# A Mamba-style mixer with a sorted expert layer on 8 cores: two places for the weights in use, first weights loaded earlier, an order column by transfers, paired small matmuls, last tiles finished one at a time

## Chip, cores and metric

The kernel runs as one program on the 8 cores of a Trainium2 chip (cores 0 to 3 are one die, 4 to 7 the other). The metric is device time in microseconds (us) of the slowest core.

## What is computed

Every core has 2048 tokens of 1024 values (half a sequence of 8192, with 3 tokens ahead of them for the convolution: a halo). There is no traffic between cores.

```python
h = layernorm(x)
xs, z = split(h @ W_in.T)                     # 2048 channels each
xc = silu(conv4(xs) + conv_b)                 # causal, per channel
dt = (xc @ W_x.T)[..., :32]                   # rank 32
a  = softplus(dt @ W_dt.T + b_dt)
x2 = x + layernorm(((xc * a) * silu(z)) @ W_out.T + h)
f  = layernorm(x2)
e  = argmax(f @ W_router)                     # one of 4 experts
hid = gelu(f @ W1[e] + b1[e])                 # 4096 wide
y  = affine_layernorm(hid @ Wo + bo + f)      # gamma, beta, eps 1e-12
out = x2 + layernorm(y)
```

## The kernel before

**Mix stage.** For 2 blocks of 1024 tokens by 16 groups of 128 channels (`gs` 0 to 31), PE makes xs and z (mix_group, L607), DVE the convolution (L972, L975), ACT the silus. Two steps behind, `pe_xp` (L646) multiplies a group's xc (128 channels x 1024 tokens) by 32 columns of W_x: a pair of matmuls, one for each half of the tokens, into banks 4 and 5, summed over 16 groups. DVE copies the 32 rows to `dt` (L982). `pe_dt` (L660) multiplies 32 rows of W_dt by a 512-token piece of `dt`, two units after one another; ACT makes the softplus (L1292, L1299) and DVE multiplies it into y (L991). The 64 units of `pe_dt` go in four-unit batches after gs 19, 22, 24, 27 and 29 (`BATCH`), and the remaining 44, two at a time, ahead of the halves of the output projection.

**Tile loop.** Over 16 tiles of 128 tokens (and five more passes), PE makes the output projection (L669 and the residual, L673), then for earlier tiles the transposes of f (L690), the logits (L700), and the rank of each token within its expert (L710, L714, L721). SP writes x2 and f to DRAM. POOL makes the inverse roots of the norms (L358 to L362), and issues the transfers of W1 tiles 4 to 6 at the start of the loop.

**Sorting.** The tokens are sorted by expert into 11 windows ("slots", 8 of 256 rows and 3 of 128). DVE makes the tables; POOL loads W1 tiles 0 to 3 (`wa`, L413) and gathers the rows of f in sorted order (`xg`, 19 transfers). PE transposes them (L745), DVE copies the result to `xsT` (L901).

**First expert layer.** W1 comes as 64 tiles (`w1_t`, 128 x 2048: one k-half `g % 2` of 128 hidden rows `m = g // 2` for all four experts). Tiles 0 to 3 (hidden rows 0 and 1) are read straight from `wa` (`pe_first_row`, L759). For g = 4 to 63 each tile lands in one of three buffers `wq`; for each slot `s` of 11, DVE copies the 512 columns of the slot's expert into the slot's part of `wc` (`dve_weights`, L1096), and `pe_expert` runs four matmuls on them (L774). ACT applies the gelu to a slot once both k-halves are in (L1318), one hidden row `m` of 11 gelus. A **row** below is two tiles g, so 88 matmuls and 11 gelus. The copy of (g, s) waits until PE has done (g-1, s), as `wc` has one place for a slot:

```python
                v.wait_ge(S["f1_pe"], f1_at(g - 1, s))
            v.tensor_copy(wc[:, 512 * s:512 * (s + 1)], wq[r][:, bass.ds(e, 512)]).then_inc(S["wc_ve"], 1)
```

**Order row.** Six steps ahead of even g from 4 to 14 (`pe_order`) make the list of tokens that turns the order back. Steps 0 to 4 give the list on one partition (`row`; L731 and ACT's L1307). Step 5 turns it into 16 columns of 128 partitions (`idxc`): 16 float32 matmuls of one partition and one column (L735), and a scaling by DVE. The column is read by the indirect transfers of the last stage.

**Second expert layer and end.** PE multiplies the 32 hidden rows of `h` by Wo (L562 for tiles 0 to 7, L576 for 8 to 11, L587 one tile at a time for 12 to 15), DVE adds f and bo out of the banks (`dve_evac`, L1135). A tile is finished in a pipeline over steps f: DVE mean (L938), ACT square and root (L1250, L1252, L1254), DVE gamma (L945) and beta (L946) with the second mean (L948), ACT again square and root, ACT normalizes (L1265, L1266), DVE adds x2 (L955), POOL writes the rows to their places (`y_out`, L463). Step f makes the mean of tile f, gamma and beta of f-1 and the sum of f-2.

The functions that the change touches, with the line numbers of the profile:

Of the kernel before, what the change touches and what calls it, by code (L numbers as in the profile page):

```python
# [15 lines left out]
TOK = 2048  # L16
# [21 lines left out]
def pack_weights(inp):  # L38
# [6 lines left out]
    d["w_x_t"] = C(f["L0_attn_W_x"][:32].T.reshape(16, 128, 32).transpose(1, 0, 2))  # L45
    d["w_dt_t"] = C(f["L0_attn_W_dt"].T.reshape(32, 2048))
# [32 lines left out]
    "w_x_t": [128, 16, 32], "w_dt_t": [32, 2048], "b_dt_p": [128, 16], "w_out_t": [128, 16, 1024],  # L79
# [11 lines left out]
    "lg_pe", "oh_ve", "rk_pe", "pos_ve", "inv_pe", "inv_ve", "ix_pe", "or_pe", "or_act", "oc_pe", "ord_ve",  # L91
# [27 lines left out]
def build():  # L119
    nc = bacc.Bacc("TRN2", target_bir_lowering=False)  # L120
    dr = {k: nc.dram_tensor(k, s, F32, kind="ExternalInput").ap() for k, s in DRAM_IN.items()}
    y_out = nc.dram_tensor("y_out", [TOK, D], F32, kind="ExternalOutput").ap()
    ln2_tok = nc.dram_tensor("ln2_tok", [TOK, D], BF16).ap()
# [33 lines left out]
    sb("b1w", [128, NWIN * 32], F32, offs["conv_w"])  # L157
    assert offs["wrt"] - offs["conv_w"] >= NWIN * 128
# [5 lines left out]
    sb("wdt", [32, 2048], BF16, R4)  # L164
# [8 lines left out]
    sb("wc", [128, NWIN * 512], BF16, R1 + 12288)  # L173
# [25 lines left out]
    sb("dt", [32, 2048], BF16, R3 + 118944)  # L199
    sb("h", [128, H_COLS], BF16, R3)  # L200
    for i in range(4):
        sb(f"wa{i}", [128, 2048], BF16, R3 + 16384 + 4096 * i)
    for i in range(16):
        sb(f"xg{i}", [128, 1024], BF16, R3 + 65536 + 2048 * i)
    sb("row", [128, TOK + WIN], F32, R3 + 81920)
# [79 lines left out]
    with contextlib.ExitStack() as es:  # L285
# [22 lines left out]
        def sp(s):  # L308
# [37 lines left out]
        def pool(g):  # L346
# [29 lines left out]
            for i in range(9):  # L376
# [25 lines left out]
            for n in range(4, 7):  # L402
# [9 lines left out]
            for n in range(4):  # L412
# [930 lines left out]
```

## Time and profile before

| what | value |
| --- | --- |
| time, median of 3 runs | 1040.6 us (1039.74 to 1042.42) |
| the profiled execution's own time | 1040.47 us |
| its span (slowest core, 3) | 1038.7 us |
| spans of die 0 / die 1 (medians of 4 cores) | 1037.7 / 1021.6 us |
| PE busy | 940.4 us, 91% |
| DVE, ACT, POOL busy | 614.3, 501.3, 223.1 us |
| moved by DMA | 134.14 MB in 51938 packets |

The span is the time from the first to the last instruction of a core. The page shows core 3; other cores are named where they are read. "Idle before" an instruction is time in which its engine waited, and the name behind the arrow is what ended it.

### The profile page before, as it was taken

The numbers are of one execution on the slowest core, as the hardware profiler recorded it, in microseconds if no ns is written. First come the engines' busy times: TensorE is split into PE (matmuls) and PEld (weight loads), VectorE is DVE, ScalarE is ACT, GpSimd is POOL, SyncE is SP. The second block draws the span as 40 slices with busy tenths as digits, with TensorE's granted clock in tenths as the row PEclk, the third lists the DMA queues.
The fourth block names the chain that finished last, engine by engine and source line by source line (L and its number), as shares of the span: only waits on it lengthen the run. The fifth ranks groups of instructions, "written<-read, shape, count | busy, mean of one in ns | idle before, by whom it ended". The sixth has DMA issues, their size and how long they took to land.

```text
span 1038.7 us, 18474 instructions; the slowest of 8 cores (1015.7 to 1038.7 us)
## 1 busy us (share of the span) xinstructions
PE 940.4 (91%) x6405; PEld 549.2 (53%) x6405; DVE 614.3 (59%) x1683; ACT 501.3 (48%) x942; POOL 223.1 (21%) x385
## 2 busy tenths in 40 slices
PE   2799999899999999932999999999999999999991
PEld 1344444334334445522888888888886444444440
DVE  4598677578766888781544555555552320256963
ACT  4465444477776764220355455555554000064863
POOL 4232211111102222226001111111114111134531
PEclk9899999899999999965899999999999999999996
DMA  9666556465524445867067577777778968987551
GB/s 229 154 136 140 73 71 111 71 103 82 91 36 128 125 129 160 136 131 214 12 102 120 86 123 123 118 115 118 123 121 142 272 88 119 171 196 251 182 196 68
DMA packets 51938, 134.14 MB, mean 129 GB/s; under 512 B 5923, under 2 KB 14371, under 8 KB 51846
## 3 DMA queue, kind: packets, MB, share of 16 engines
q0 software_dynamic: 41472, 101.84, 53.6%
q1 hardware_dynamic: 10374, 31.12, 10.7%
q8 instruction: 52, 0.85, 0.3%
q14 instruction: 40, 0.33, 0.1%
HBM read 179.44 MB, written 20.98 MB: 193 GB/s over the span
## 4 chain that ended last, share of the span: by engine, by line
PE 84%; DVE 7%; issue 3%; another core or an unknown queue 2%; ACT 2%; DMA 1%; POOL 1%; DVEq 0%; SPq 0%; ACTq 0%; POOLq 0%
PE ps L774 23%; PE ps L607 21%; PE ps L562 11%; PE ps L669 10%; PE ps L587 5%; PE ps L576 5%; PE ps L759 2%; DVE wc L1096 2%; PE ps L660 2%; PE ps L646 1%; DVE acc L975 1%; DMA x<-x_loc 1%; PE ps L745 1%; PE ps L690 1%
## 5 line engine op out<-in xcount | busy, mean ns | idle before, releaser
L774 PE MATMUL ps<-xsT,wc 128*128 128x256 bf16 (+1 forms) x2640 | 263.1, 259 | 3.7 <-ACT h L1318 0.3
L774 PEld LDWEIGHTS ps<-xsT,wc 128*128 128x128 bf16 x2640 | 223.6, 98 | 42.9 <-DVE wc L1096 12.3
L607 PE MATMUL ps<-lnT,win 128*128 128x512 bf16 (+1 forms) x1152 | 237.1, 362 | 5.4 <-issue 3.7
L1318 ACT ACTIVATE h<-ps,b1w 128x256 f32 (+1 forms) x352 | 157.3, 447 | 162.7 <-PE ps L774 104.8
L1096 DVE COPY wc<-wq 128x512 bf16 x660 | 154.3, 289 | 121.3 <-PE ps L774 115.3
L607 PEld LDWEIGHTS ps<-lnT,win 128*128 128x128 bf16 x1152 | 102.1, 99 | 137.6 <-issue 27.6
L975 DVE SCALAR_TENSOR_TENSOR acc<-xs,conv_w,acc 128x512 f32<-128x512 bf16 x192 | 129.8, 744 | 0.0
L669 PE MATMUL ps<-wout,y 128*128 128x512 bf16 x512 | 116.0, 379 | 0.0
L562 PE MATMUL ps<-wq,h 128*128 128x512 bf16 x512 | 110.7, 379 | 1.7 <-ACT h L1318 1.7
L1250 ACT ACTIVATE junk<-Y,fsc 128x1024 bf16<-128x1024 f32 x32 | 36.5, 1140 | 148.1 <-DVE fsc L938 141.4
L469 POOL DMA_DIRECT2D wq<-w_t x60 | 31.8, 530 | 280.7 <-DVE wc L1096 252.5
L562 PEld LDWEIGHTS ps<-wq,h 128*128 128x128 bf16 x512 | 50.0, 98 | 62.0 <-issue 1.8
L669 PEld LDWEIGHTS ps<-wout,y 128*128 128x128 bf16 x512 | 47.7, 98 | 62.0 <-issue 9.1
L1135 DVE SCALAR_TENSOR_TENSOR Y<-ps,Y 128x512 f32<-128x512 f32 x32 | 21.9, 690 | 84.3 <-PE ps L562 71.0
L370 POOL DMA_DIRECT2D win<-w_in_t x64 | 35.4, 553 | 166.6 <-PE ps L607 166.5
L972 DVE TENSOR_SCALAR acc<-xs,conv_w 128x512 f32<-128x512 bf16 x64 | 30.4, 487 | 51.8 <-ACT xs L1285 51.7
L1285 ACT CAST xs<-ps 128x512 bf16<-128x512 f32 x64 | 37.3, 590 | 46.6 <-PE ps L607 46.6
L587 PE MATMUL ps<-h 128*128 128x512 bf16 x256 | 55.4, 379 | 0.0
L576 PE MATMUL ps<-h 128*128 128x512 bf16 x256 | 55.4, 379 | 0.0
L1292 ACT ACTIVATE ps<-ps,b_dt 128x512 f32<-128x512 f32 x64 | 39.7, 660 | 16.4 <-PE ps L660 16.4
L1192 ACT ACTIVATE sz<-ps 128x512 bf16<-128x512 f32 x64 | 37.1, 594 | 21.2 <-PE ps L607 20.0
L358 POOL TENSOR_SCALAR ve<-mv 128x1 f32<-128x1 f32 (+1 forms) x49 | 11.8, 240 | 148.0 <-DVE mv L801 147.8
(171 smaller groups left out, 932.2 us busy)
## 6 DMA issues: line engine op xcount, KB each, us to landing
wq<-w_t POOLq DMA_DIRECT2D x60, 512.0 KB, 5.6
x<-x_loc SPq DMA_DIRECT2D x32, 512.0 KB, 5.7
win<-w_in_t POOLq DMA_DIRECT2D x64, 256.0 KB, 4.3
x_tok<-x SPq DMA_DIRECT2D x16, 512.5 KB, 8.3
wq<-wo_t POOLq DMA_DIRECT2D x16, 512.0 KB, 7.5
h<-wo_t POOLq DMA_DIRECT2D x7, 1024.0 KB, 12.1
wout<-w_out_t POOLq DMA_DIRECT2D x8, 512.0 KB, 7.1
ln_tok<-ln SPq DMA_DIRECT2D x16, 256.0 KB, 3.2
```

The lines of the kernel that those rows point to most:

```text
L562: ins = t.matmul(PS[j][:], h[:, a:a + 128], wq[i][:, 512 * k:512 * (k + 1)], start=(m == 0), stop=(m == 31), skip_group_check=True)
L576: ins = t.matmul(PS[b][:], h[:, c:c + 128], h[:, wc:wc + 512], start=(m == 0), stop=(m == 31), skip_group_check=True)
L587: ins = t.matmul(PS[b][:], h[:, c:c + 128], h[:, wc:wc + 512], start=(m == 0), stop=(m == 31))
L607: ins = t.matmul(PS[q % 4][:, 0:n], win[slot][:, 128 * k:128 * (k + 1)], lnT[:, k, c0:c0 + n], start=(k == 0), stop=(k == 7))
L669: t.matmul(PS[bank][:], yv[:, k, 128 * it:128 * (it + 1)], wout[:, k, 512 * half:512 * (half + 1)], start=(k == 0), stop=False, skip_group ...
L774: ins = t.matmul(ps_slot(s), wc[:, 512 * s + 128 * k:512 * s + 128 * (k + 1)], xs_slot(s)[:, 4 * kh + k, :], start=(kh == 0 and k == 0 and ...
L975: v.scalar_tensor_tensor(o, src, wcol, o, ALU.mult, ALU.add).then_inc(S["cv_ve" if tap == 3 else "cv_tap"], 1)
L1096: v.tensor_copy(wc[:, 512 * s:512 * (s + 1)], wq[r][:, bass.ds(e, 512)]).then_inc(S["wc_ve"], 1)
L1192: s.activation(sz[gs % 2][:, 512 * j:512 * (j + 1)], PS[q % 4][:], AF.Silu).then_inc(S["mix_act"], 1)
L1285: s.copy(dst[:, 4 + 512 * j:4 + 512 * (j + 1)], PS[q % 4][:]).then_inc(S["mix_act"], 1)
L1292: s.activation(ps[:], ps[:], AF.Exp, bias=T["b_dt"][:, n % 16:n % 16 + 1]).then_inc(S["ex_act"], 1)
L1318: s.activation(h[:, bass.ds(v + hrow(m), width(w))], ps, AF.Gelu, bias=T["b1w"][:, 32 * w + m:32 * w + m + 1]).then_inc(S["g_act"], 1)
```

## The change

Its parts, by the names above:

1. **Two places for a slot's weights.** Odd g use `wc`; even g use new buffers `wd`, `we` and a twelfth piece of `wc` (`wc_place`). The copy of (g, s) waits for PE's (g-2, s).
2. **First weights in the tile loop.** W1 tiles 2 to 6 are issued at the start of the tile loop, tiles 0 and 1 behind two more waits. In `h` the places of the hidden rows and of Wo shift, and `beta` is loaded with `bo` and `gamma` after the first expert layer.
3. **Order column by transfers.** `row` holds int32; SP writes it to DRAM and reads it back as a column.
4. **Pairs of small matmuls.** W_x is doubled to 64 columns and W_dt stacked four times on 128 partitions. The two matmuls of a pair use different columns (L646) or different row groups (L660) of PE's array.
5. **Start of the second layer.** Its first banks are taken in the order 6, 4, 5, 7, 0 to 3, and bank 6 waits for the order row alone. Each group of Wo rows that goes into `h` is issued one step earlier.
6. **Last tiles singly.** DVE finishes tiles 12 to 15 one after another; the normalization of ACT becomes a subtraction of DVE and part of the last sum.

```diff
@@ part 4
-                ins = t.matmul(PS[4 + j][0:32, :], T["wx"][:, 32 * s16:32 * s16 + 32],
+                ins = t.matmul(PS[4 + j][64 * j:64 * j + 64, :], T["wx"][:, 64 * s16:64 * s16 + 64],
                                xc[gs % 3][:, 512 * j:512 * (j + 1)], start=(s16 == 0), stop=(s16 == 15),
                                skip_group_check=True)
...
-            t.matmul(dt_buf(u)[0][:], T["wdt"][:, 128 * c:128 * (c + 1)], T["dt"][:, 512 * blk:512 * (blk + 1)],
-                     start=True, stop=True).then_inc(S["sp_pe"], 1)
+            r = 64 * (blk % 2) + 32 * (c % 2)
+            t.matmul(dt_buf(u)[0][:], T["wdt"][r:r + 32, 128 * c:128 * (c + 1)],
+                     T["dt"][r:r + 32, 512 * (blk // 2):512 * (blk // 2 + 1)], start=True, stop=True,
+                     tile_position=(r, 0)).then_inc(S["sp_pe"], 1)
...
@@ part 1
+        if g % 2:
+            return wc[:, 512 * s:512 * (s + 1)]
+        if s < 6:
+            return T["wd"][:, 512 * s:512 * (s + 1)]
+        return T["we"][:, 512 * (s - 6):512 * (s - 5)] if s < 10 else wc[:, 512 * 11:512 * 12]
...
             if g >= 5:
-                v.wait_ge(S["f1_pe"], f1_at(g - 1, s))
+                v.wait_ge(S["f1_pe"], f1_at(g - 2, s) if g >= 6 else 2 * NWIN)
@@ part 2
             g.wait_ge(S["pz_ve"], 32)
             g.wait_ge(S["xc_act"], 32)
-            for n in range(4, 7):
+            for n in range(2, 7):
+                load_w1(g, n)
+            g.wait_ge(S["xp_pe"], 32)
+            g.wait_ge(S["ya_ve"], 20)
+            for n in range(2):
                 load_w1(g, n)
...
-            for n in range(4):
-                g.dma_start(out=wa[n][:], in_=dr["w1_t"][n]).then_inc(WA[n], 16)
@@ part 3
-            s.wait_ge(S["sp_pe"], 64)
+            s.wait_ge(S["or_act"], 5)
+            s.dma_start(out=order, in_=T["row"][0:1, 0:TOK]).then_inc(S["ord_out"], 16)
+            s.wait_ge(S["ord_out"], 16)
+            s.dma_start(out=T["idxc"][:], in_=order[0].rearrange("(t p) -> p t", p=128),
+                        allow_slow_non_contiguous=True).then_inc(S["ord_in"], 16)
+            s.wait_ge(S["f1_pe"], f1_at(63, 10))
             s.dma_start(out=T["beta"][:], in_=dr["bgb_t"][2]).then_inc(S["beta"], 16)
...
-                if g % 2 == 0 and g <= 14:
+                if g % 2 == 0 and g <= 12:
                     pe_order(t, g // 2 - 2)
...
-                    v.tensor_scalar(T["idxc"][:], PS[6][:, 0:16], -2.0, None, ALU.mult).then_inc(S["ord_ve"], 1)
...
                 if m == 19:
-                    s.wait_ge(S["oc_pe"], 1)
+                    s.wait_ge(S["ord_out"], 16)
@@ part 5
-                    if c == 0 and j == 6:
-                        t.wait_ge(S["ord_ve"], 1)
-                    elif c == 0:
-                        s = min(j, 6)
-                        t.wait_ge(S["g_act"], NWIN * 31 + (s + 8 if s < 4 else s + 1))
+                    if c == 0:
+                        t.wait_ge(S["or_act"] if j == 0 else S["g_act"], 5 if j == 0 else NWIN * 31 + j + 4)
@@ part 6, DVE
+            for t in range(12, NT):
+                z, x2, k = Y[t - 12], T[f"x2g{t % 5}"], 8 * t
...
+                v.wait_ge(YS[t - 12], 32)
+                v.wait_ge(S["fin1_ve"], t + 1)
+                after(v.scalar_tensor_tensor(z[:], Y[t - 8][:], fsc[:, k:k + 1], T["gamma"][:], ALU.add, ALU.mult))
+                v.wait_ge(S["rs1_act"], t + 1)
+                after(v.scalar_tensor_tensor(z[:], z[:], fsc[:, k + 2:k + 3], T["beta"][:], ALU.mult, ALU.add,
+                                             accum_out=fsc[:, k + 3:k + 4]))
+                after(v.tensor_scalar(fsc[:, k + 4:k + 5], fsc[:, k + 3:k + 4], -1.0 / D, None, ALU.mult))
+                v.tensor_scalar(z[:], z[:], fsc[:, k + 4:k + 5], None, ALU.add).then_inc(S["fin2_ve"], 1)
+                v.wait_ge(GG[t % 5], 16 * (t // 5 + 1))
+                after(v.tensor_scalar(x2[:, 0:D], x2[:, 0:D], x2[:, D:D + 1], None, ALU.add))
+                v.wait_ge(S["nrm2_act"], t + 1)
+                v.scalar_tensor_tensor(z[:], z[:], fsc[:, k + 6:k + 7], x2[:, 0:D], ALU.mult, ALU.add
+                                       ).then_inc(S["res_ve"], 1)
```

How the instructions stand on their engines, at three places. First, PE at the end of hidden row 6 and the start of row 7 in the first expert layer, before (`xsT_132` is the tokens, `wc_108` the weights in use, `ps` the banks, `row_176` the order row):

```order
L774 MATMUL ps2<-xsT_132,wc_108 128x128 x4
L774 MATMUL ps3<-xsT_132,wc_108 128x128 x4
L735 MATMUL ps6<-negh_59,row_176 128x1 x16
L774 MATMUL ps4<-xsT_132,wc_108 128x256 x4
L774 MATMUL ps5<-xsT_132,wc_108 128x256 x4
L774 MATMUL ps7<-xsT_132,wc_108 128x256 x4
```

The same place with the change (`xsT_133` the tokens; `wd_108`, `we_109` and `wc_107` the places of weights):

```order
L786 MATMUL ps2<-xsT_133,wc_107 128x128 x4
L786 MATMUL ps3<-xsT_133,wc_107 128x128 x4
L786 MATMUL ps4<-xsT_133,wd_108 128x256 x4
L786 MATMUL ps5<-xsT_133,wd_108 128x256 x4
L786 MATMUL ps7<-xsT_133,we_109 128x256 x4
```

The 16 one-column matmuls between the rows are gone, and row 7 reads other buffers than row 6 did in its second half.

Second, POOL's queue at the start of the tile loop, before (with what each waits for):

```order
L399 DMA wout<-w_out_t 128x2048
L469 DMA wq_102<-w_t 128x2048 [waits xc_act,pz_ve]
L469 DMA wq_103<-w_t 128x2048
L469 DMA wq_104<-w_t 128x2048
L358 TENSOR_SCALAR ve<-mv 128x1 [waits bn1_ve,x2]
```

and with the change:

```order
L414 DMA wout<-w_out_t 128x2048
L488 DMA wa_159<-w_t 128x2048 [waits xc_act,pz_ve]
L488 DMA wa_161<-w_t 128x2048
L488 DMA wq_101<-w_t 128x2048
L488 DMA wq_102<-w_t 128x2048
L488 DMA wq_103<-w_t 128x2048
L488 DMA wa_158<-w_t 128x2048 [waits ya_ve,xp_pe]
L488 DMA wa_160<-w_t 128x2048
L373 TENSOR_SCALAR ve<-mv 128x1 [waits bn1_ve,x2]
```

The four `wa` transfers, which stood behind the last tile's inverse roots, now stand ahead of the first tile's.

Third, the last rows of DVE, before (two tiles, interleaved; `fsc` holds a tile's means and roots):

```order
L945 SCALAR_TENSOR_TENSOR Y_140<-Y_140,fsc,gamma 128x1024 [waits rs1_act]
L946 SCALAR_TENSOR_TENSOR Y_140,fsc<-Y_140,fsc,beta 128x1024 [waits chain_ve]
L948 TENSOR_SCALAR fsc<-fsc 128x1 [waits chain_ve]
L955 SCALAR_TENSOR_TENSOR Y_139<-Y_139,x2g_112 128x1024 [waits nrm2_act,gg3]
L945 SCALAR_TENSOR_TENSOR Y_141<-Y_141,fsc,gamma 128x1024 [waits rs1_act]
L946 SCALAR_TENSOR_TENSOR Y_141,fsc<-Y_141,fsc,beta 128x1024 [waits chain_ve]
L948 TENSOR_SCALAR fsc<-fsc 128x1 [waits chain_ve]
L955 SCALAR_TENSOR_TENSOR Y_140<-Y_140,x2g_113 128x1024 [waits nrm2_act,gg4]
L955 SCALAR_TENSOR_TENSOR Y_141<-Y_141,x2g_109 128x1024 [waits nrm2_act,gg0]
```

and with the change (the last tile whole):

```order
L1162 SCALAR_TENSOR_TENSOR Y_142,sums<-ps,Y_142 128x512 [waits yb_ve,fa_pe] x2
L984 TENSOR_SCALAR fsc<-sums 128x1 [waits ev_ve]
L969 SCALAR_TENSOR_TENSOR Y_138<-Y_142,fsc,gamma 128x1024 [waits fin1_ve,ys3]
L971 SCALAR_TENSOR_TENSOR Y_138,fsc<-Y_138,fsc,beta 128x1024 [waits rs1_act,chain_ve]
L973 TENSOR_SCALAR fsc<-fsc 128x1 [waits chain_ve]
L974 TENSOR_SCALAR Y_138<-Y_138,fsc 128x1024 [waits chain_ve]
L976 TENSOR_SCALAR x2g_110<-x2g_110 128x1024 [waits gg0]
L978 SCALAR_TENSOR_TENSOR Y_138<-Y_138,fsc,x2g_110 128x1024 [waits nrm2_act,chain_ve]
```

No instruction of tile 14 stands between those of tile 15, and gamma writes to another buffer than it reads, which adds the wait `ys3`.

## Rows read from the trace of the kernel before

**Rows 1.** Spans and granted clock of two cores

```profile
core 3: 1038.7 us, clock 0.957
core 4: 1022.5 us, clock 0.965
```

**Rows 2.** Expert layer: busy of PE, PEld, DVE, ACT, POOL, clock, DMA share

```profile
521.50:795.50 274.00, 268.93 (x2688) 229.25 (x2689) 151.48 (x650) 149.33 (x338) 33.27 (x61) 0.99 0.71 115
```

**Rows 3.** Chain that ended last, mix stage: start, duration (us), what

```profile
200.02 0.53 PE ps L660 x2
200.55 0.54 PE ps L646 x2
...
209.27 0.10 issue
...
285.80 0.71 ACT ps L1292 x2
```

**Rows 4.** The same chain, tile loop

```profile
374.23 0.61 PE ps L690 x8
...
383.78 0.61 PE ps L690 x8
```

**Rows 5.** Chain of core 3, gather

```profile
475.49 6.09 another core or an unknown queue
...
482.30 11.73 another core or an unknown queue
```

**Rows 6.** Chain of core 4, gather

```profile
468.73 6.41 DMA xg<-ln_tok,idxw
```

**Rows 7.** Chain of core 3, first expert layer

```profile
521.48 8.49 PE ps L774 x88
...
565.38 4.91 PE ps L735 x32
570.29 10.45 PE ps L774 x88
...
582.39 7.19 PE ps L774 x76
...
591.23 7.19 PE ps L774 x76
```

**Rows 8.** Timeline, a row's start: start, duration, instruction, count, idle before

```profile
623.16 2.74 DVE L1096 COPY wc<-wq 128x512 bf16 x11 [0.77 <-PE ps L774]
...
624.65 0.48 ACT L1318 ACTIVATE h<-ps,b1w 128x256 f32 x1 [0.19 <-PE ps L774]
625.24 0.34 PEld L774 LDWEIGHTS ps<-xsT,wc 128*128 128x128 bf16 x4 [0.16 <-DVE wc L1096]
625.31 0.47 ACT L1318 ACTIVATE h<-ps,b1w 128x256 f32 x1 [0.19 <-ACT h L1318]
```

**Rows 9.** Costliest groups (page): busy, mean ns, idle before and its releaser

```profile
L774 PEld LDWEIGHTS ps<-xsT,wc 128*128 128x128 bf16 x2640 | 223.6, 98 | 42.9 <-DVE wc L1096 12.3
...
L562 PE MATMUL ps<-wq,h 128*128 128x512 bf16 x512 | 110.7, 379 | 1.7 <-ACT h L1318 1.7
```

**Rows 10.** Timeline of the end

```profile
1016.68 0.69 DVE L1135 SCALAR_TENSOR_TENSOR Y<-ps,Y 128x512 f32<-128x512 f32 x1 [6.21 <-PE ps L587]
...
1017.66 1.15 ACT L1250 ACTIVATE junk<-Y,fsc 128x1024 bf16<-128x1024 f32 x1 [7.70 <-DVE fsc L938]
...
1018.86 1.28 DVE L946 SCALAR_TENSOR_TENSOR Y<-Y,fsc,beta 128x1024 f32<-128x1024 f32 x1
...
1019.26 0.20 ACT L1254 ACTIVATE fsc<-fsc 128x1 f32<-128x1 f32 x1
...
1027.80 1.28 DVE L955 SCALAR_TENSOR_TENSOR Y<-Y,x2g 128x1024 f32<-128x1024 f32 x1 [2.33 <-ACT Y L1266]
1029.36 0.96 POOL L463 DMA_INDIRECT y_out<-Y,idxc  x1 [2.63 <-DMA y_out<-Y,idxc]
```

**Rows 11.** DMA queue of POOL (page): packets, MB, share of 16 engines

```profile
q0 software_dynamic: 41472, 101.84, 53.6%
```

More of the change, by code:

```diff
@@ L198, in build @@
         sb(f"lnb{i}", [128, 1024], BF16, R3 + 118944 + 2048 * i)
-    sb("dt", [32, 2048], BF16, R3 + 118944)
+    sb("wx", [128, 1024], BF16, R3 + 127136)
+    sb("dt", [128, 1024], BF16, R3 + 118944)
     sb("h", [128, H_COLS], BF16, R3)
-    for i in range(4):
-        sb(f"wa{i}", [128, 2048], BF16, R3 + 16384 + 4096 * i)
+    for i in range(2):
+        sb(f"wa{i}", [128, 2048], BF16, R3 + 120992 + 4096 * i)
+        sb(f"wa{2 + i}", [128, 2048], BF16, R1 + 12288 + 4096 * i)
     for i in range(16):
         sb(f"xg{i}", [128, 1024], BF16, R3 + 65536 + 2048 * i)
-    sb("row", [128, TOK + WIN], F32, R3 + 81920)
+    sb("row", [128, TOK + WIN], I32, R3 + 81920)
     lnT = T["lnT"][:].rearrange("p (k w) -> p k w", w=LW)
@@ L585, in pe @@
                         c = hrow(m) + 128 * tile
-                        wc = hslot(m) + 512 * half
-                        ins = t.matmul(PS[b][:], h[:, c:c + 128], h[:, wc:wc + 512],
+                        wc = hrow(m) + 512 * half
+                        ins = t.matmul(out_bank(b)[:], h[:, c:c + 128], h[:, wc:wc + 512],
                                        start=(m == 0), stop=(m == 31))
@@ L727, in pe_order @@
                 t.wait_ge(S["or_act"], r)
-            if r < 5:
-                for c in range(4 * r, min(4 * r + 4, NCH)):
-                    j = 128 * (c - 4 * r)
-                    ins = t.matmul(PS[6][0:1, j:j + 128], T["sel"][:, c:c + 1], T["inv"][:], start=True, stop=True)
-                ins.then_inc(S["or_pe"], 1)
-            else:
-                for i in range(NT):
-                    ins = t.matmul(PS[6][:, i:i + 1], T["row"][0:1, 128 * i:128 * (i + 1)], T["negh"][0:1, 0:1],
-                                   start=True, stop=True)
-                ins.then_inc(S["oc_pe"], 1)
+            for c in range(4 * r, min(4 * r + 4, NCH)):
+                j = 128 * (c - 4 * r)
+                ins = t.matmul(PS[6][0:1, j:j + 128], T["sel"][:, c:c + 1], T["inv"][:], start=True, stop=True)
+            ins.then_inc(S["or_pe"], 1)
         def pe_win_transpose(t, s):
@@ L923, in dve @@
             v.wait_ge(S["beta"], 16)
-            for f in range(NT + 3):
+            for f in range(14):
                 if f == 7:
@@ L1249, in final_rstd @@
                 k = 8 * tile + c
-                after(s.activation(T["junk"][:], Y[tile % 8][:], AF.Square, bias=fsc[:, k:k + 1],
-                                   accum_out=fsc[:, k + 1:k + 2]))
+                if tile >= 12 and c == 4:
+                    after(s.activation(T["junk"][:], Y[tile - 12][:], AF.Square, accum_out=fsc[:, k + 1:k + 2]))
+                else:
+                    after(s.activation(T["junk"][:], Y[tile % 8][:], AF.Square, bias=fsc[:, k:k + 1],
+                                       accum_out=fsc[:, k + 1:k + 2]))
                 after(s.activation(fsc[:, k + 2:k + 3], fsc[:, k + 1:k + 2], AF.Ln, scale=1.0 / D,
@@ L1254, in final_rstd @@
                 return s.activation(fsc[:, k + 2:k + 3], fsc[:, k + 2:k + 3], AF.Exp, scale=-0.5)
-            for f in range(NT + 1):
-                if f < NT:
+            for f in range(13):
+                if f < 12:
                     s.wait_ge(S["fin1_ve"], f + 1)
@@ L1267, in act @@
                                  bias=fsc[:, k + 7:k + 8]).then_inc(S["nrm2_act"], 1)
+            for tile in range(12, NT):
+                s.wait_ge(S["fin1_ve"], tile + 1)
+                final_rstd(tile, 0, 0).then_inc(S["rs1_act"], 1)
+                s.wait_ge(S["fin2_ve"], tile + 1)
+                final_rstd(tile, 4, 1).then_inc(S["nrm2_act"], 1)
         def act_xs(s, gs, after):
```

116 lines of the change are left out of this document (59 added, 57 removed).

## The prediction

> **What bounds the kernel now.** I read the spans of the cores first: core 3, on die 0, sets the time at 1038.7 us, while core 4 on die 1 ends at 1022.5 [rows 1]. So there are two things to predict: what the change does to any core, and what it does to the 16 us by which die 0 is later. The profiled execution took 1040.47, its span 1038.7, so 1.8 us lie outside the span; the median of the runs shown, 1040.6, is within 0.2 of it, and I sum against 1040.5. A measurement of this kernel can tell about 0.3% (3 us) from no change.
>
> Then the chain of waits, stage by stage. Most of it is PE; in the expert layer PE is busy 268.93 of 274.00 us at granted clock 0.99 [rows 2]. What shortens PE's own work, or the few pieces of the chain that are not PE, shortens the kernel; DVE, ACT and POOL have room in most stages. The pieces not of PE are the gather (two waits of 6.09 and 11.73 us on die 0 [rows 5], absent on core 4), a string of ACT and DVE work from 285.80 on [rows 3], and the end after the last evacuation, 22 us.
>
> **The change part by part.**
>
> Pairs of small matmuls. A matmul of 512 columns takes 110.7/512 = 0.216 us [rows 9]. A pair stands in the chain with 0.53 or 0.54 [rows 3], which is twice that and 0.10 for the change of shape. If the two run side by side, a pair costs 0.31 and 0.22 is saved; if not, nothing. The trace has no such pair, so 0 and 0.22 are the bounds; I take 0.22, as the two now share neither columns (L646) nor rows (L660) of the array. What it is worth depends on cover. There are 32 pairs of each kind. Up to 285.80, 28 pairs of L646 and 5 first pairs of L660 batches have run; in the four batches before, PE resumes 0.10 after ACT's softplus chain let it go (209.27 is one of the four [rows 3]), so the pairs just ahead of that (4 of L646, 4 of L660) only lengthen PE's wait. That leaves 24 + 5 pairs, 29 x 0.22 = 6.4. From 285.80 to the start of the output projection ACT and DVE set the time, so nothing is saved. In the tile loop the first four tiles have 8 pairs that count, 1.8; later the loop repeats every 9.55 us (374.23 to 383.78 [rows 4]), a round through DVE's ranks and ACT that PE only waits on, so the other 14 pairs give nothing. The doubled output of L646 costs nothing (a matmul's time goes by its columns of data, and the weight load lies beside it), and neither does the larger `wdt` transfer, which lands long before its use.
>
> The Trainium skill ("TensorE: Matmul & The Clock Gate", Part 3, Packing small matmuls) says that matmuls in different row or column groups run at the same time, starting some 4 ns apart; no run here shows it yet. By it the sum stands as above. Against the change speaks the skill's "TensorEngine Tiling (Array Packing)", Key Properties: changing the tiling mode drains the engine. The 0.10 per pair may be that drain, paid before as well; were each pair now to pay it a second time, 29 + 8 pairs would give back 3.7 us, 1024.1.
>
> Order column. In row 7, 4.91 us of L735 and 10.45 for its 88 matmuls at a lower clock make 15.36; a row takes 591.23 - 582.39 = 8.84 [rows 7]. Gain 6.5. SP's two transfers are not waited for until hidden row 19 (ACT, for the write) and the second layer (POOL, for the column), some 100 and 210 us later, and on SP's queue only `beta`, `bo` and `gamma` stand behind them. The DVE scaling is off the chain.
>
> Two places for weights. The page puts 12.3 us of idle time of weight loads to DVE's copies [rows 9]. The timeline denies it: DVE's eleven copies run one after another from 623.16 to 625.90, 0.25 each and well ahead of PE's slots, while the loads of PE at 625.24 come 0.11 after the end of the gelu of 624.65 (625.13), and the next gelu follows 0.66 later, at 625.31 [rows 8]. PE waits there for banks, at ACT's pace, and copies made earlier don't change that. Taken at 0. Were it the copies, a row would come down from 8.84 to the 8.49 of 521.48 [rows 7]: 0.35 x 25 rows, with some longer ones about 10 us. Both ends kept.
>
> First weights in the tile loop. POOL's queue takes four more transfers ahead of tile 0's roots, the last two after waits that end before the loop needs those roots: 0. At the gather they take 2 MB, with `beta` 2.5 MB, out of the stretch in which core 4 waits 6.41 us for its first `xg` [rows 6]. By how much that wait shrinks no row says; between 1 and 2 us I take 1.5, on a core without the die 0 waits. On core 3 those waits end at 494.03 = 482.30 + 11.73 [rows 5] whatever PE has done by then, so I count 0.
>
> Start of the second layer. PE waits 1.7 us for the last gelus [rows 9]. Bank 6 needs the order row only and the next banks one gelu more each, at 0.66 a gelu against 0.86 for four matmuls: gain 1.7. The loads of Wo a step earlier lie beside PE: 0.
>
> Last tiles singly. Before: evacuation at 1016.68, last sum from 1027.80 to 1029.08, transfer at 1029.36 [rows 10]. The new chain from the same rows: evacuation, mean and start of the square, 0.98 (to 1017.66); square, logarithm and exponential to 1019.46, 1.80; beta with its sum 1.36; second mean 0.15; subtraction (no row; between 0.64 and 1.28, half and all of L946's, 0.9 taken); square to exponential without waits 1.84; last sum 1.28. That is 8.3, and 0.4 for the steps between engines, 0.1 each as from evacuation to square: 8.7, so the sum ends at 1025.4 against 1029.1. The addition of x2 lies beside the second square. Gain 3.7 (3.3 to 4.0, by the subtraction's ends). The new wait `ys3` is for tile 11's rows, written long before. ACT's work shrinks.
>
> Sum on core 3: 6.4 + 1.8 + 6.5 + 1.7 + 3.7 = 20.1, so 1040.5 - 20.1 = 1020.4.
>
> **The rivals.**
>
> (a) My forecast: the die 0 waits of 6.09 and 11.73 stay. 1020.4. For it: they are on all four cores of one die, their releaser isn't on the core, and nothing in the change speaks of it.
>
> (b) The die 0 waits go with the 2.5 MB that no longer load beside the gathers. Then cores like core 4 set the time: 1022.5 + 1.8 - 20.1 - 1.5 = 1002.7. For it: the waits lie just where these loads and the gathers meet. Against: core 4 does the same at the same time without them.
>
> (c) The pairs do not run side by side: 8.2 less gain, 1028.6.
>
> (d) Copies did bound the rows: 10 more gain, 1010.4.
>
> (e) Slower. The order column comes as 2048 pieces of 4 bytes. If such a piece holds an engine as long as an average one of POOL's queue, 0.536 x 16 x 1038.7/41472 = 0.215 us [rows 11], they take 2048 x 0.215/16 = 27.5 us of all 16 engines beside a stage that uses 0.71 of them [rows 2]; with W1 tiles behind them PE stands still for most of that: 1020.4 + 27.5 = 1047.9. It decides against the change from (20.1 + 3) x 16/2048 = 0.18 us a piece. Against: 4 bytes are far less than the 2.4 KB of that average packet, so the price is an upper end, and 0.29 of the engines is free.
>
> The Trainium skill ("DMA: Bandwidth & Descriptors", Rules for kernel authors) says that a non-contiguous last dimension is lowered to one descriptor per element, which is what makes 2048 pieces here; no row shows such a transfer.
>
> (f) The change does not do what it says in a part (another wait brings the 6.5 or the 3.7 back as another wait): 1024 to 1027.
>
> **How the numbers follow.** Chances: (a) 0.42, (b) 0.31, (c) 0.10, (d) 0.06, (f) 0.05, (e) 0.06. The likeliest gives 1020.4. Its own range is 1016 to 1024. The range of 1000 to 1029 takes in (b) with 2.7 us for its own sum, (c), (d) and (f); it leaves out (e) and the tails of (b) and (c), under 0.2. Faster by over 0.3% are all but (e) and a little of (f): 0.92; slower by over 0.3% is most of (e), 0.05; within 0.3%, 0.03.
>
> **What would show it.** In the changed profile: L646 and L660 pairs in the chain at 0.31 instead of 0.53; no one-column matmuls and 8.8 us for row 7; rows of the expert layer still at 8.84, with loads 0.11 behind gelus (d would give 8.5); PE going from the expert layer to the second layer without a gap; 8.7 us from the last evacuation's start to the last sum; and on die 0 a wait in DVE's copies of `xsT` that ends as a whole die (a) or is gone (b). What would prove me wrong: W1 tiles landing late after the order column (e), a longer tile period of the projection, or a wait for `wa`.

## The result and the profile after

The changed kernel takes 1027.2 us (median of 4 runs) against 1040.4 for the kernel before beside it: ratio 0.987, 95% interval 0.9857 to 0.9884. The profiled execution took 1027.27 with a span of 1025.2. That is 13.2 us less; 20.1 were forecast. The kernel is faster, and the time lies in the stated range of 1000 to 1029, but a third of the gain is missing: it lies outside the 1016 to 1024 that the forecast (a) gave for itself, and just above (f)'s 1027. One of the four runs took 1095.1 us, with granted clocks of 0.88 to 0.91 on die 0, and the ratio leaves it out.

Spans of the cores after, to be read beside [rows 1]:

```profile
core 3: 1025.2 us, clock 0.957
core 4: 1005.8 us, clock 0.967
...
die 0 (median of its cores): 1021.5 us, clock 0.958
die 1 (median of its cores): 1005.4 us, clock 0.967
```

Both dies gained 16 us in the median, and the 16 us between them stayed. Core 3 gained 13.5, its die's mean 15.6 (1037.6 to 1022.0, by the table): cores of one kernel differ by some us in the mix stage, and the slowest counts.

The stages tell more. The table is worked out from first and last starts of a few lines on each core, and gives the mean of a die's four cores. On core 3 after, two of these lines are:

```profile
L687 PE MATMUL ps<-wout,y x512: 376/379/390, 292.9 to 437.7; 128*128 128x512 bf16 x171
...
L603 PE MATMUL ps<-h x256: 379/379/379, 947.3 to 1002.4; 128*128 128x512 bf16 x128
```

"Gather" runs from the last matmul of the projection to the first of the expert layer (L774, now L786), "expert" from there to the second layer's first (L562, now L578), "output" to PE's last (L587, now L603), "lag" to the last evacuation (L1135, now L1162), "finish" to POOL's last issue, and the landing of that takes 9.3 everywhere.

| kernel, die | to end of projection | gather | expert | output | lag | finish |
| --- | --- | --- | --- | --- | --- | --- |
| before, die 0 | 443.3 | 77.2 | 273.9 | 220.7 | 0.4 | 12.7 |
| before, die 1 | 443.7 | 60.4 | 273.0 | 220.8 | 0.4 | 12.7 |
| after, die 0 | 435.6 | 77.2 | 265.5 | 220.7 | 5.0 | 8.6 |
| after, die 1 | 435.8 | 60.2 | 265.6 | 220.8 | 5.0 | 8.6 |

So the first 8 us and the 8 us of the expert layer came nearly as forecast, the gather gave nothing on either die, and the end gave 4.1 in "finish" and took 4.6 in "lag".

**Pairs.** The chain in the mix stage on core 4, to be read beside [rows 3]: a pair of L646 (now L662) takes 0.34 instead of 0.54, and the groups repeat every 7.55 us.

```profile
129.99 0.34 PE ps L662 x2
...
137.54 0.34 PE ps L662 x2
```

A pair of L660 (now L677), 0.53 before, takes 0.32 just ahead of a pair of L662 and in the tile loop, and 0.41 between full-width matmuls. Core 3:

```profile
220.94 0.32 PE ps L677 x2
...
225.16 0.41 PE ps L677 x2
```

**Expert layer.** The chain at rows 7 and 8 of core 3, beside [rows 7]: there are no one-column matmuls, and a row takes 570.33 - 561.48 = 8.85 as before. In the timeline, weight loads follow gelus at ACT's pace of 0.66 as in [rows 8]: 604.34, 605.00.

```profile
561.48 7.63 PE ps L786 x80
...
570.33 7.63 PE ps L786 x80
```

```profile
603.75 0.48 ACT L1353 ACTIVATE h<-ps,b1w 128x256 f32 x1 [0.19 <-PE ps L786]
...
604.34 0.35 PEld L786 LDWEIGHTS ps<-xsT,wd 128*128 128x128 bf16 x4 [0.16 <-DVE wc L1123]
604.41 0.47 ACT L1353 ACTIVATE h<-ps,b1w 128x256 f32 x1 [0.19 <-ACT h L1353]
...
605.00 0.34 PEld L786 LDWEIGHTS ps<-xsT,we 128*128 128x128 bf16 x4 [0.32 <-DVE wd L1123]
```

The profile still names DVE's copies as the releaser, though they now have twice the room: the load begins 0.11 behind the end of a gelu (603.75 + 0.48 = 604.23).

The start of the last row and of the second layer on core 3, before and after, part the stage in two:

```profile
786.63 4.77 PE ps L774 x48
...
795.47 4.69 PE ps L562 x21
```

```profile
774.58 7.18 PE ps L786 x76
781.75 13.38 PE ps L578 x62
```

From the first row (521.48 before [rows 7], 515.90 after) to the last it is 265.15 before and 258.68 after, 6.5 us less; from there to the second layer 8.84 and 7.17, 1.7 us less.

**Gather.** The chain of core 3, beside [rows 5]: the waits before DVE's copies of `xsT` are there, 14.65 and 3.00 ahead of the third and the fourth copy instead of 6.09 and 11.73 ahead of the second and the third. Core 4 has none.

```profile
470.84 14.65 issue
...
486.18 3.00 another core or an unknown queue
```

What is late there can be read from two engines. DVE's third copy waits for PE's third group of transposes; POOL's last gather waits for the same count of the same semaphore. In the timelines of PE, DVE and POOL on core 3 (PE's row holds the second and the third group):

```profile
466.82 2.13 PE L757 MATMUL ps<-id_bf,xg 128*128 128x128 bf16 x16 [0.73 <-issue]
...
485.49 0.69 DVE L913 COPY xsT<-ps 128x1024 bf16<-128x1024 bf16 x1 [14.65 <-issue]
...
485.72 0.94 POOL L437 DMA_INDIRECT xg<-ln_tok,idxw  x1 [2.51 <-issue]
```

PE has ended the third group at 468.95 and goes on to the fourth at 470.98; both other engines go on 16.5 us behind that end, 0.23 us after one another (494.05 and 494.28 before). So it is not DVE, and not one transfer that lands late: PE's count reaches both late. The data of the gathers move meanwhile, at 171 to 266 GB/s; of the 40 slices of 455 to 500 us, 1.125 us each, the fifteenth (470.75) to the twenty-seventh (485.4) are the wait:

```profile
GB/s 0 0 0 0 0 0 0 157 131 229 215 237 208 229 204 171 200 175 204 266 226 222 233 215 226 226 219 4 55 178 0 0 0 0 0 15 0 0 0 0
```

**The end.** The timeline of DVE and POOL on core 3, beside [rows 10]: the first evacuation of tiles 12, 13, 14 and 15, the second of tile 15, and POOL's last transfer. The first two rows are the first evacuations of tiles 12 and 13 before.

```profile
986.18 0.68 DVE L1135 SCALAR_TENSOR_TENSOR Y<-ps,Y 128x512 f32<-128x512 f32 x1
...
992.71 0.68 DVE L1135 SCALAR_TENSOR_TENSOR Y<-ps,Y 128x512 f32<-128x512 f32 x1
```

```profile
979.90 0.69 DVE L1162 SCALAR_TENSOR_TENSOR Y<-ps,Y 128x512 f32<-128x512 f32 x1
...
988.72 0.69 DVE L1162 SCALAR_TENSOR_TENSOR Y<-ps,Y 128x512 f32<-128x512 f32 x1
...
997.91 0.68 DVE L1162 SCALAR_TENSOR_TENSOR Y<-ps,Y 128x512 f32<-128x512 f32 x1
...
1006.74 0.68 DVE L1162 SCALAR_TENSOR_TENSOR Y<-ps,Y 128x512 f32<-128x512 f32 x1
...
1007.35 0.69 DVE L1162 SCALAR_TENSOR_TENSOR Y<-ps,Y 128x512 f32<-128x512 f32 x1
...
1015.92 0.96 POOL L481 DMA_INDIRECT y_out<-Y,idxc  x1 [7.85 <-DVE Y L978]
```

None of the evacuations shows an idle time ahead of it: DVE comes late to each. PE runs the four tiles from 947.3 to 1002.8, 13.9 us each, so tile 12 was ready at 961.2 and waited 18.7 us for DVE. From there DVE needs 8.8 to 9.2 us a tile, 1.7 to 2.1 of them idle, waiting for ACT, and it hasn't caught up when tile 15 is ready. From the last evacuation to POOL's issue it is 8.57 (12.68 before).

### The profile page after: what moved, and what is told of

It reads as the page before. It is cut to its first block, busy times and chain, and to the rows that moved or that the text cites. A ratio compares the mean times of both kernels' runs of the same rounds, so it can differ in the third digit from the quotient of the medians.

```text
span 1025.2 us, 18420 instructions; the slowest of 8 cores (1004.1 to 1025.2 us)
## 1 busy us (share of the span) xinstructions
PE 922.6 (90%) x6373; PEld 542.9 (53%) x6373; DVE 646.1 (63%) x1690; ACT 495.2 (48%) x934; POOL 221.7 (22%) x385
## 4 chain that ended last, share of the span: by engine, by line
PE 80%; DVE 6%; issue 5%; ACT 5%; DMA 1%; POOL 1%; another core or an unknown queue 0%; DVEq 0%; SPq 0%; POOLq 0%; ACTq 0%
PE ps L786 24%; PE ps L623 22%; PE ps L578 11%; PE ps L687 10%; PE ps L592 5%; PE ps L771 2%; ACT junk L1280 1%; PE ps L677 1%; DMA x<-x_loc 1%; DVE acc L1002 1%; PE ps L757 1%; PE ps L662 1%; ACT Y L1296 1%; PE ps L708 1%; PE ps L614 1%
## 5 line engine op out<-in xcount | busy, mean ns | idle before, releaser
L786 PE MATMUL ps<-xsT,wc 128*128 128x256 bf16 (+1 forms) x1440 | 136.5, 255 | 0.0
L786 PEld LDWEIGHTS ps<-xsT,wc 128*128 128x128 bf16 x1440 | 123.2, 98 | 11.6
L1123 DVE COPY wc<-wq 128x512 bf16 x360 | 99.7, 298 | 35.3 <-PE ps L786 7.9
L578 PE MATMUL ps<-wq,h 128*128 128x512 bf16 x512 | 110.7, 379 | 0.0
L786 PE MATMUL ps<-xsT,wd 128*128 128x256 bf16 x720 | 105.0, 272 | 2.3 <-ACT h L1353 0.5
L1280 ACT ACTIVATE junk<-Y,fsc 128x1024 bf16<-128x1024 f32 x28 | 31.9, 1139 | 143.7 <-DVE fsc L984 140.0
L578 PEld LDWEIGHTS ps<-wq,h 128*128 128x128 bf16 x512 | 50.1, 98 | 60.2
L1123 DVE COPY wd<-wq 128x512 bf16 x180 | 52.8, 294 | 33.7 <-PE ps L786 19.0
L786 PEld LDWEIGHTS ps<-xsT,wd 128*128 128x128 bf16 x720 | 62.6, 97 | 19.6 <-DVE wd L1123 7.6
L1162 DVE SCALAR_TENSOR_TENSOR Y<-ps,Y 128x512 f32<-128x512 f32 x32 | 21.5, 689 | 69.7 <-PE ps L578 69.1
L786 PE MATMUL ps<-xsT,we 128*128 128x256 bf16 (+1 forms) x480 | 59.1, 245 | 1.6
L592 PE MATMUL ps<-h 128*128 128x512 bf16 x256 | 55.4, 379 | 0.0
```

The costliest lines, as they stand in the source:

```text
L578: ins = t.matmul(out_bank(j)[:], h[:, a:a + 128], wq[i][:, 512 * k:512 * (k + 1)], start=(m == 0), stop=(m == 31), skip_group_check=True)
L592: ins = t.matmul(out_bank(b)[:], h[:, c:c + 128], h[:, wc:wc + 512], start=(m == 0), stop=(m == 31), skip_group_check=True)
L786: ins = t.matmul(ps_slot(s), wc_place(g, s)[:, 128 * k:128 * (k + 1)], xs_slot(s)[:, 4 * kh + k, :], start=(kh == 0 and k == 0 and s < 7), ...
L1123: v.tensor_copy(wc_place(g, s), wq[r][:, bass.ds(e, 512)]).then_inc(S["wc_ve"], 1)
L1280: after(s.activation(T["junk"][:], Y[tile % 8][:], AF.Square, bias=fsc[:, k:k + 1], accum_out=fsc[:, k + 1:k + 2]))
```

## The experiments

The times of the kernels are compared with the kernel before run beside each (1040.0 to 1041.3), and by stages. In the experiments' profiles it is die 1 that waits in the gather stage, and die 0 that doesn't; I call them the waiting and the free die. The experiments ran on three chips.

**Tile 15 alone singly** (`tail15`)

```diff
-            for t in range(12, NT):
+            for t in range(15, NT):
                 z, x2, k = Y[t - 12], T[f"x2g{t % 5}"], 8 * t
```

with the pipeline of steps, ACT's loop and POOL's buffers running to tile 14.

> The changed kernel, but only tile 15 is finished singly; tiles 12 to 14 stay in the pipeline of steps. In the changed kernel the evacuation of tile 12 began at 979.90 and each single tile took DVE 8.82 us, so tile 15's began at 1006.74, 3.97 us after PE's last matmul (1002.77). Theory A (DVE's backlog, not PE, sets the end): the last evacuation follows PE's last matmul within 0.2 us, and the time is 3.9 us less than the changed kernel's, 1023.3. Theory B (the wait for the last transfers, or ACT, sets the end whatever DVE does): within 1 us of the changed kernel's 1027.2.

1021.6 us, ratio 0.981 (0.9797 to 0.9822). Theory A. The lag is 0.4 again and the finish stays 8.6. Core 5, the end:

```profile
999.43 0.68 DVE L1166 SCALAR_TENSOR_TENSOR Y<-ps,Y 128x512 f32<-128x512 f32 x1
...
1000.92 0.69 DVE L1166 SCALAR_TENSOR_TENSOR Y<-ps,Y 128x512 f32<-128x512 f32 x1 [0.80 <-PE ps L603]
...
1009.49 0.96 POOL L481 DMA_INDIRECT y_out<-Y,idxc  x1 [8.73 <-DVE Y L982]
```

The last evacuation waits for PE now. The stages give 4.6 us, and so does the difference that counts, from the second evacuation; the expectation's 3.97 went by the first one. The medians of the runs differ by 5.6.

**Pairs on the same part of the array, with 128 columns** (`pairs_apart`), with W_x stacked four times to fill them

```diff
-                ins = t.matmul(PS[4 + j][64 * j:64 * j + 64, :], T["wx"][:, 64 * s16:64 * s16 + 64],
+                ins = t.matmul(PS[4 + j][:], T["wx"][:, 128 * s16:128 * s16 + 128],
...
-            r = 64 * (blk % 2) + 32 * (c % 2)
+            r = 64 * (blk % 2)
```

> The changed kernel with the small matmuls of a pair on the same part of the array again: W_x stacked to 128 columns so that both matmuls of L646 use all columns, and the two of L660 on the same 32 rows. Nothing else moves. Theory A (the pairs' overlap gave the 4.9 us up to the projection and 1.4 in the tile loop): pairs at 0.53 in the chain, projection starting at 305.6, 6.3 us more than the changed kernel, 1033.5. Theory B (the overlap gave nothing on the chain, something else in the mix stage did): 1027.2. By the prediction's sizes it would be 8.2 more, 1035.4.

1032.0 us, ratio 0.9901 (0.9886 to 0.9916): between the two. The projection ends at 440.0 (after 435.7, before 443.5). The chain shows why: the period in the mix stage is 7.54, as with overlap.

```profile
122.36 7.11 PE ps L623 x40
129.46 0.43 PE ps L662 x2
129.90 7.11 PE ps L623 x40
```

Two full-width matmuls take 0.43, exactly 2 x 0.216, and the 40 matmuls between them 7.11 instead of 7.21. There is no change of shape left, which had cost 0.10 on each side. What the run loses comes later: in the mean of the cores the first pair of L677 starts at 195.3 (195.0 in the changed kernel), the projection at 292.6 (290.5), and it ends at 440.0 (435.7). So the 4.3 us lie where the pairs of L677 stand, which no longer overlap. This was no clean undoing of both, so another was made.

**Pairs on the same part of the array, shapes kept** (`pairs_same`)

```diff
-                ins = t.matmul(PS[4 + j][64 * j:64 * j + 64, :], T["wx"][:, 64 * s16:64 * s16 + 64],
+                ins = t.matmul(PS[4 + j][0:64, :], T["wx"][:, 64 * s16:64 * s16 + 64],
...
-            r = 64 * (blk % 2) + 32 * (c % 2)
+            r = 64 * (blk % 2)
...
-                v.tensor_copy(T["dt"][64 * j:64 * j + 64, 512 * hh:512 * (hh + 1)], PS[4 + j][64 * j:64 * j + 64, :]
+                v.tensor_copy(T["dt"][64 * j:64 * j + 64, 512 * hh:512 * (hh + 1)], PS[4 + j][0:64, :]
```

> The changed kernel with the pairs undone without a change of shape: both matmuls of L646 write banks 4 and 5 at columns 0 to 63, both of L660 use the same 32 rows. The earlier undoing had 128 columns in L646, whose period in the mix stage stayed at 7.54 us, as in the changed kernel: it took away the two changes of shape, 0.10 each, instead of one matmul. Theory A (the overlap of a pair saves 0.20 in L646 and 0.12 in L660): period 7.75 in the mix stage, undisturbed die 6 us above the changed kernel's 1005.4, time about 1033. Theory B (overlap is not what saves, the wider weights are): period 7.55, 1027.2.

1036.5 us, ratio 0.9947 (0.993 to 0.9963). Theory A, by the period; the time is 3.5 above the 1033 expected. The 0.12 for L660 in the expectation goes by the 0.41 alone.

```profile
130.71 0.55 PE ps L662 x2
131.26 7.21 PE ps L623 x40
138.47 0.55 PE ps L662 x2
```

The period is 7.76, and the projection ends at 443.3, where it did before. So overlap is worth 443.3 - 435.7 = 7.6 us. The time is 9.3 above the changed kernel's. On the waiting die the gather took 81.0 instead of 77.2 (80.5 in `pairs_apart`), on the free die 61.0 instead of 60.2; why a later start makes that wait longer is not shown.

**One place** (`one_place`)

```diff
-                v.wait_ge(S["f1_pe"], f1_at(g - 2, s) if g >= 6 else 2 * NWIN)
+                v.wait_ge(S["f1_pe"], f1_at(g - 1, s))
```

> The changed kernel, but DVE's copy of a slot's weights waits for PE's tile g-1 again, in the places of the change. Theory A (rows start at the pace of ACT's gelus, 0.66 us each, so earlier copies are worth nothing): 1027.2, rows at 8.84. Theory B (two places paid for something that the row period hides): up to 10 us more.

1029.9 us in the median and 1024.5 at the least, ratio 0.9876 (0.9853 to 0.9898), an interval that takes in the changed kernel's 0.987. The expert stage takes 265.5 us, to 0.1 that of the changed kernel. Theory A: two places are worth nothing.

**Order column by PE** (`order_by_pe`): part 3 undone, with L735's matmuls and DVE's scaling of the kernel before.

> The changed kernel with the order column made by PE's 16 one-column matmuls ahead of row 7 and DVE's scaling again, and no transfers for it; the second layer's bank 6 then waits for the column. Theory A: row 7 takes 15.4 us instead of 8.84, 6.5 us more on every core (undisturbed die 1011.9, time about 1033.7). Theory B (the column's cost overlaps another wait in this version): less than 3 us more.

1032.8 us, ratio 0.993 (0.9913 to 0.9946). Theory A. The chain of core 0:

```profile
542.61 3.66 PE ps L748 x32
546.27 10.55 PE ps L787 x92
```

14.2 us for a row that otherwise takes 8.84, and the expert stage is 5.7 us longer (271.2). That is less than the 6.5 that the part gave in the kernel before, where the same matmuls took 4.91 instead of 3.66 [rows 7]. The piece that the prediction feared is cheap: the column landed 6.6 us after its issue on core 3, and the queue's 2066 packets between 550 and 570 us of the changed kernel's profile hold

```profile
q1 hardware_dynamic: 2066, 0.02, 6.4%
```

0.064 x 16 x 20/2066 = 0.010 us of an engine each, against the 0.18 at which they would have made the kernel slower.

**First weights late** (`first_late`)

```diff
-            for n in range(2, 7):
-                load_w1(g, n)
-            g.wait_ge(S["xp_pe"], 32)
-            g.wait_ge(S["ya_ve"], 20)
-            for n in range(2):
+            for n in range(4, 7):
                 load_w1(g, n)
...
             g.wait_ge(S["op_pe"], NT)
+            for n in range(4):
+                load_w1(g, n)
```

> The changed kernel, but the W1 tiles 0 to 3 are issued after the last tile's projection again, just ahead of the gathers. Theory A (as predicted): the undisturbed die's cores end 1 to 2 us later than in the changed kernel (median 1005.4), the other die 0 to 1 later. Theory B (the early loads give nothing, PE waits for the first gather in both): no difference on either die.

1025.9 us, ratio 0.9864 (0.9849 to 0.988). Theory B: the gather takes 60.2 us on the free die and 77.1 on the other, as in the changed kernel.

**Plain transfers in place of the gathers** (`direct_loads`)

```diff
-                g.indirect_dma_start(out=T[f"xg{c % 16}"][:], out_offset=None, in_=ln2_tok,
-                                     in_offset=bass.IndirectOffsetOnAxis(ap=T["idxw"][:, c:c + 1], axis=0)
-                                     ).then_inc(GX[c % 16], 16)
+                g.dma_start(out=T[f"xg{c % 16}"][:], in_=ln2_tok[128 * (c % 16):128 * (c % 16 + 1), :]
+                            ).then_inc(GX[c % 16], 16)
```

> The changed kernel with the 19 sorted gathers of f replaced by 19 plain transfers of the same sizes from the same DRAM tensor, in token order, on the same queue; the expert layer then works on unsorted tokens. It asks what holds die 0 back in the gather stage (15.5 us from DVE's second copy of xsT on, on its four cores alone). Theory A (the indirect transfers' row addresses or index reads, contended between the cores of die 0): the wait is gone, die 0 ends with die 1, about 1010. Theory B (traffic of any kind while PE starts): the wait stays, about 1025 to 1027. Theory C (not the transfers at all, but something of die 0 at this point of the program): stays, and lies at the same place after PE's first transposes.

This kernel leaves out the sorting of the rows, and so does the next: the output is not the one asked for, but PE has the same work (the expert stage takes 265.6 us in both). 1008.1 us, ratio 0.9689 (0.9675 to 0.9704). Theory A: no die waits.

```profile
die 0 (median of its cores): 1003.1 us, clock 0.968
die 1 (median of its cores): 1004.0 us, clock 0.968
```

And that with more transfers under way: POOL issues one each 0.53 us, and on core 3 they take 7.1 us in the median to land, so some 13 are in flight (an estimate from these two numbers). In the changed kernel it issues one each 1.25, and on the free die's core 5 they land after 4.1, so 3 or 4 are.

**Gathers in the tokens' own order** (`in_order`)

```diff
-            v.tensor_copy(T["idxw"][:], PS[7][:, 40:40 + NCH]).then_inc(S["idx_ve"], 1)
+            after(v.tensor_copy(T["idxw"][:, 0:16], kt[:, K_TID:K_TID + 16]))
+            v.tensor_copy(T["idxw"][:, 16:NCH], kt[:, K_TID:K_TID + NCH - 16]).then_inc(S["idx_ve"], 1)
```

> The changed kernel with the table of the 19 gathers filled with the token numbers in order: the transfers are indirect as before, but read 128 rows that lie behind one another in DRAM; the expert layer then works on unsorted tokens. Theory A (the scattered rows are what one die waits for): no wait, both dies end near 1005, 1007 to 1009. Theory B (indirect transfers as such, by their addresses that POOL writes one by one): one die waits as before, 1025 to 1029.

1026.25 us, ratio 0.9865 (0.984 to 0.989). Theory B: not the rows, but indirect transfers as such.

```profile
die 0 (median of its cores): 1003.9 us, clock 0.967
die 1 (median of its cores): 1022.4 us, clock 0.959
```

**At most 6 gathers ahead of PE** (`paced`): issued and not yet transposed

```diff
-                if c >= 16:
-                    g.wait_ge(S["xt_pe"], c - 15)
+                if c >= 6:
+                    g.wait_ge(S["xt_pe"], c - 5)
```

> The changed kernel, but POOL issues the gather c (from 6 on) only when PE has transposed gather c-5, so that at most 6 of the 19 are in flight or unread; before it issued one each 1.25 us without waiting (up to 16). On the undisturbed die a gather takes about 4.7 us to land and PE takes two in 2.64 us, so the window costs it 0 to 2 us. Theory A (the wait of the one die comes from many indirect transfers outstanding at once): it goes, and the time is 1009 to 1013. Theory B (it comes from indirect transfers as such, or from the rows they read): it stays, 1026 to 1030.

1015.9 us, ratio 0.9756 (0.9741 to 0.9771). Nearer theory A than B, though above its 1013, as not all of the wait goes: the waiting die's gather takes 65.8 instead of 77.2 us, the free die's 60.5. In POOL's timeline of core 7, a wait for room:

```profile
466.89 0.95 POOL L437 DMA_INDIRECT xg<-ln_tok,idxw  x1 [0.27 <-issue]
470.58 0.94 POOL L437 DMA_INDIRECT xg<-ln_tok,idxw  x1 [2.74 <-remote]
```

**Both findings, 5 and 4 ahead** (`tail15_paced5`, `tail15_paced4`)

> Both findings together: only tile 15 singly, and the gather c issued when PE has transposed gather c-4 (5 in flight at most; the run with 6 left the contended die 7.6 us behind). If the wait of one die goes by the number in flight, that die ends 4 to 6 us behind the other, and the other at 1000 to 1001: 1006 to 1009 in all. If one more less in flight does nothing or starves PE: 1010 to 1012.

> The same with at most 4 gathers in flight. A gather lands after 4.7 us and PE needs one each 1.32 us, so 4 are 0 to 1 short on an undisturbed die (5 us more over the stage at most); on the contended die it is a further step down. If contention still dominates: 1004 to 1007; if the gathers' latency does: 1008 to 1013 on both dies.

With 5: 1008.45 us, ratio 0.970 (0.9677 to 0.9723). With 4: 1009.4, ratio 0.9696 (0.9674 to 0.9717), no difference that can be told. With 5 ahead the gather stage takes 60.9 us on the free die and 64.4 on the other, with 4 it takes 63.5 and 64.2: the tighter bound costs the free die 2.6 us and gives the waiting die 0.2. Both beat both kernels; the one with 5 is 3.0% faster than the kernel before.

```profile
die 0 (median of its cores): 1002.0 us, clock 0.969
die 1 (median of its cores): 1004.6 us, clock 0.969
```

**The kernel before with 5 ahead** (`before_paced`): the same edit with `c >= 5` and `c - 4`, alone.

> The kernel before with one edit: the gather c (from 5 on) is issued when PE has transposed gather c-4. If the wait of one die (17 us between the dies' medians) comes from the number of indirect transfers in flight there too, the dies end within 5 us and the time is 1024 to 1029, by that edit alone about as much as by the whole change (1027.2). If in the kernel before it was the four W1 tiles and beta that load beside the gathers: 1036 to 1041.

1027.9 us, ratio 0.9886 (0.987 to 0.9902). The gather stage takes 66.5 us on the waiting die instead of 77.2, and 61.2 on the free one. The wait was of the same kind in the kernel before, and this one edit there is worth as much as the whole change.

```profile
die 0 (median of its cores): 1020.6 us, clock 0.965
die 1 (median of its cores): 1023.7 us, clock 0.967
```

## Why the prediction was right or wrong

The condition of (a) came: the wait of one die stayed, and the gain is that of the other parts. Its size did not: 13.2 where the sum was 20.1, outside (a)'s own range. That the time lies in the range of 1000 to 1029 is owed to the room made for (b), (c) and (f), and not to the sum.

- **Pairs**, 8.2 forecast: 7.6 to 7.8 in the mean of the cores, by the table and by `pairs_same`. On core 3, which sets the time, 437.7 against 444.1 is 6.4: its term was 1.8 too large. Of these, 0.7 are the tile loop (1.1 us for 1.8, from the projection's first matmul, 298.2 before and 292.9 after, to its last) and 0.7 a later start of this core (its first pair of L646 at 60.5 instead of 59.8). A pair of L646 saved 0.20, one of L660 0.21 or 0.12. The Trainium skill says that matmuls in different groups run at the same time ("TensorE: Matmul & The Clock Gate", Part 3, Packing small matmuls); 0.34 and 0.32 for two agree. The Trainium skill also says that changing the tiling mode drains the engine ("TensorEngine Tiling (Array Packing)", Key Properties). That agrees as well, in the way that the prediction took as likely: the 0.10 a change was paid before too, and in the pairs of L646 `pairs_apart` got rid of it.
- **Order column**, 6.5, and **start of the second layer**, 1.7: together 8.2, measured 8.4 and 7.4 on the two dies. On core 3 the rows put 6.5 and 1.7 on them, as forecast, and PE goes into the second layer without the gap; undoing the first in the changed kernel cost 5.7 (`order_by_pe`).
- **Two places**, 0: right, as `one_place` shows.
- **First weights**, 0 on the waiting die, 1.5 on the other: 0 on both. The stretch of 60 us didn't depend on the 2.5 MB.
- **Last tiles**, 3.7: here the prediction failed. The chain behind the last evacuation was near (8.3 to the end of the last sum for 8.7 forecast, and 8.57 to POOL's issue; gain 4.1 for 3.7). The step that failed is "evacuation at 1016.68" as the place where the new chain starts. Before, DVE had waited 6.21 us for PE there [rows 10], and I took that room as given without pricing what the change does to tiles 12 to 14. A pipelined tile takes DVE about 6.5 us (evacuations of tiles 12 and 13 at 986.18 and 992.71 before; 1.2 of it adds bo to a later tile), a single one 8.8 to 9.2, with DVE's waits for ACT no longer filled by another tile's work. And the single tiles begin 18.7 us behind PE, where tile 12 began 11.1 behind it before (ready at 975.1), as DVE first runs the pipeline of tile 11 empty. That costs 4.6 us, more than the shorter chain gives; `tail15` gets it back.
- **The wait of one die.** That it stays was right; that the loads beside the gathers were its possible cause (rival b) was wrong, since `first_late` with 2 MB of them and the changed kernel without wait the same. Its reading for core 3, that the waits end at 494.03 whatever PE has done by then, was wrong too: they end at 489.2, as the first gather goes at 461.4 instead of 467.7. By that reading the pairs would have gained nothing on this die; the sum counted them all the same, and they came through. What the wait takes is indirect transfers (`direct_loads`, `in_order`) and POOL running far ahead of PE: with up to 16 ahead the waiting die's gather stage is 17 us longer than the free die's, with at most 6 ahead 5.3, with 5 3.5. With 4 it is 0.7, but there most of the step is the free die getting slower. A bound on how far POOL runs ahead also slows its issuing and spreads it out, so these runs do not tell the number of transfers from their rate. What in the chip makes PE's count late on all four cores of a die, and why on that die (die 1 on all three chips of the experiments; in one run of the kernel before, with two cores of die 0 late as well, at 1033.5 and 1036.0), stays open; no run here separates that.
- **Rivals** (c) and (d) are refuted by `pairs_same` and `one_place`, (e) by 0.010 us a piece. The mechanism of (f), one part whose gain comes back as another wait, is what happened to the last tiles.

On core 3, then, from the same line starts as in the table: the projection's end gave 6.4 for 8.2 (1.8 less), the gather took 0.8 more than before (78.2 for 77.4, 0 forecast), the expert stage gave 8.3 for 8.2, the lag took 4.5, and the finish gave 4.1 for 3.7: 20.1 - 1.8 - 0.8 + 0.1 - 4.5 + 0.4 = 13.5, the difference of the spans.

## What to carry to other kernels

A shorter chain at the end only pays if the engine is idle when the chain starts: price the same edit on the units before the last, and apply it to the last alone. When one die is late in a stage with many indirect transfers, look at how far their issue runs ahead of the consumer, and bound it there before moving loads around. And before pairing small matmuls, try them at full width: where a change of shape cost 0.10 us, half a matmul, overlap and full width gave the same period for L646.

## What the runs showed of the hardware

- 19 indirect transfers issued up to 16 ahead of PE held back all four cores of one die by 17 us; 19 plain ones of the same size, issued at more than twice that rate, did not, and indirect ones of rows in order did. On core 3 two engines saw the same count of PE 16.5 us after PE's last instruction for it had ended, while the data of the transfers kept moving at 171 to 266 GB/s.
- 2048 pieces of 4 bytes took 0.010 us of a DMA engine each, and landed in 6.6 us (core 3).
- A change between a 128-column matmul and one of 32 or 64 columns cost 0.10 us each way (7.21 against 7.11 for the 40 matmuls between, and 0.54 against 0.43 for the pair).
